# First attention in a function of its own: keys in two row groups, transposes and value products in runs of three or four chunks

### Which function is being tuned?

```python
q = _split_heads(q @ wq_k + wq_b, H)          # 16 heads, dh = 8
logits = jnp.einsum('bhqd,bhkd->bhqk', q, k) / jnp.sqrt(dh)
logits = logits + ((1.0 - mask) * -1000000000.0)[:, None, :, :]
attn = jax.nn.softmax(logits, axis=-1)
attn = attn * group_prob[:, None, :, :]
out = jnp.einsum('bhqk,bhkd->bhqd', attn, v)
return out.transpose(0, 2, 1, 3).reshape(...) @ wo_k + wo_b
```

### What does the change do?

The first attention gets a function of its own. The keys of a unit lie in two halves on two row groups of PE, with the same queries on both; PE turns three or four chunks, then takes the value products of the three or four before them; there are three transpose banks, shared with the turning of the output; ACT copies the chunks of a group before its exponential; the output bank is one instead of two and DVE, not ACT, reads it; POOL makes the mask term instead of DVE; the batches are written out, not looped, with an order that runs on across them; slots for probabilities go from 16 to 12.

```diff
+def weighed_attention(nc, kept, w, k_stack, v_rows, q_stack, x_rows, x_new_rows):
+    HALF = -(-S2 // 2)
+    CUTS = ((0, BANK), (BANK, HALF))
+    ORDER = (0, 1, 8, 2, 3, 9, 4, 5, 10, 6, 7, 11, 12)
+    GROUP = ((0, 3), (3, 6), (6, 9), (9, KT))
+    AHEAD = 8
+    NSLOT = 12
+    NPT = 8
+    TRING = 3
...
+        for q in range(4 * TSTEPS + 4):
+            step, j = divmod(q, 4)
+            if unit and not unit_late and q + AHEAD < TUNITS:
+                unit(q + AHEAD)
+            if turn and step < TSTEPS:
+                for pos in range(*GROUP[j]):
+                    turn(step * KT + pos)
+            if step and j == 1 and turn_o:
+                turn_o(step - 1)
...
+            if value and 0 < q <= 4 * TSTEPS:
+                was, i = divmod(q - 1, 4)
+                for pos in range(*GROUP[i]):
+                    value(was * KT + pos)
+            if unit and unit_late and q + AHEAD < TUNITS:
+                unit(q + AHEAD)
+            if step and j == 0 and collect:
+                collect(step - 1)
...
+            @block.tensor
+                def unit(n):
...
+                    if n:
+                        pe.wait_ge(masked, n)
+                    for n0, n1 in CUTS:
+                        for half in range(2):
+                            rows = slice(half * 64, half * 64 + ROWS)
+                            last = nc.tensor.matmul(s_ps[:, half, n0:n1], queries[rows, qt, h, :], keys[rows, h, n0:n1], start=True, stop=True)
...
+                walk(unit, turn, value, None, turn_o, rows, project)
...
+            @block.scalar
+                walk(unit, turn, None, None, None, rows, None, unit_late=True)
...
+            @block.vector
+                walk(unit, turn, None, collect, turn_o, None, project)
...
 def attention_phase(...):
+    if layer == 0:
+        return weighed_attention(nc, kept, w, k_stack, v_rows, q_stack, x_rows, x_new_rows)
```

More of the change, by code:

```diff
@@ L860, in _, with key_width, where, chunk_at @@
                     walk(unit, None, None, None, turn, None, project)
+def weighed_attention(nc, kept, w, k_stack, v_rows, q_stack, x_rows, x_new_rows):
+    ident, gates = kept["ident"], kept["gates"]
+    GT = 8
+    HALF = -(-S2 // 2)
+    WIDE = 2 * HALF
+    CUTS = ((0, BANK), (BANK, HALF))
+    ORDER = (0, 1, 8, 2, 3, 9, 4, 5, 10, 6, 7, 11, 12)
+    GROUP = ((0, 3), (3, 6), (6, 9), (9, KT))
+    NA, NV = GT, KT - GT
+    TSTEPS = B * STEPS
+    TUNITS = B * UNITS
+    AHEAD = 8
+    NSLOT = 12
+    NPT = 8
+    TRING = 3
+    FAR = 1e30
+    def key_width(kt):
+        return P if kt < KT - 1 else TAIL
+    def where(step):
+        b, s = divmod(step, STEPS)
+        return b, s // NG, s % NG
+    def chunk_at(n):
+        step, pos = divmod(n, KT)
+        return step, pos, ORDER[pos]
+    def by_act(kt):
+        return kt < GT
+    def outs(n):
+        step, pos, kt = chunk_at(n)
+        return step * (NA if by_act(kt) else NV) + sum(by_act(k) == by_act(kt) for k in ORDER[:pos]) + 1
+    def walk(unit=None, turn=None, value=None, collect=None, turn_o=None, rows=None, project=None, unit_late=False):
+        for n in range(AHEAD):
+            if unit:
+                unit(n)
+        for q in range(4 * TSTEPS + 4):
[7 more added lines that the diff above has]
+                turn_o(step - 1)
+            if step and j == 2 and step % NG == 0 and rows:
+                rows(step // NG - 1)
+            if step and j == 3 and step % NG == 0 and project:
+                project(step // NG - 1)
+            if value and 0 < q <= 4 * TSTEPS:
[6 more added lines that the diff above has]
+                collect(step - 1)
+    banks = []
+    walk(turn=lambda n: banks.append(("chunk", n)), turn_o=lambda n: banks.append(("o", n)),
+         rows=lambda n: banks.append(("rows", n)), project=lambda n: banks.append(("project", n)))
+    bank_number = {what: n for n, what in enumerate(banks)}
+    def bank_of(kind, i):
+        return bank_number[kind, i] % TRING
+    with ExitStack() as ctx:
+        c = Chip(nc, ctx, "attention0")
+        keys, queries = c.sb("keys", [P, H, HALF + 1], BF16), c.sb("queries", [P, QT, H, P], BF16)
+        values = c.sb("values", [P, NG, KT, 32])
+        mask, away = c.sb("mask", [P, S2], I32), c.sb("away", [P, QT, WIDE])
+        side, side_t = c.sb("side", [P, QT, GT * P]), c.sb("side_t", [P, QT, KT - GT, P])
+        prob = c.sb("prob", [P, NSLOT, WIDE])
+        lowest, total, inverse = c.sb("lowest", [P, UNITS]), c.sb("total", [P, UNITS]), c.sb("inverse", [P, UNITS])
+        turned_sb = c.sb("turned_sb", [P, NPT, BANK])
+        o_sb, o_rows, o_t = c.sb("o_sb", [P, P]), c.sb("o_rows", [P, P]), c.sb("o_t", [P, P])
+        wo, bo = c.sb("wo", [P, P]), c.sb("bo", [P, P])
+        x_old, x_new = c.sb("x_old", [P, QT, P]), c.sb("x_new", [P, QT, P])
+        s_ps, t_ps, o_ps = c.ps("s_ps", [P, 2, 2 * BANK]), c.ps("t_ps", [P, TRING, BANK]), c.ps("o_ps", [P, BANK])
+        weights_in, bias_made, o_cleared, pads_made = (c.sem(n) for n in ("weights_in", "bias_made", "o_cleared", "pads_made"))
+        keys_in = [c.sem(f"keys_in{g}") for g in range(NG)]
+        values_in = [c.sem(f"values_in{g}") for g in range(NG)]
+        queries_in, side_in, side_t_in, x_in, x_stored = (
+            [c.sem(f"{n}{q}") for q in range(QT)] for n in ("queries_in", "side_in", "side_t_in", "x_in", "x_stored"))
+        mask_in, away_made, x_ready = c.sem("mask_in"), c.sem("away_made"), c.sem("x_ready")
+        scored, masked, exped, weighted = (c.sem(n) for n in ("scored", "masked", "exped", "weighted"))
+        turned, out_by_act, out_by_dve, valued = (c.sem(n) for n in ("turned", "out_by_act", "out_by_dve", "valued"))
+        o_out, o_turned, inverse_made, o_normed = (c.sem(n) for n in ("o_out", "o_turned", "inverse_made", "o_normed"))
+        rows_turned, rows_out, projected, finished = (c.sem(n) for n in ("rows_turned", "rows_out", "projected", "finished"))
+        with nc.Block() as block:
+            @block.sync
+            def _(sp):
+                sp.dma_start(wo[:], w["wo0"]).then_inc(weights_in, 16)
+                sp.dma_start(bo[:], w["bo0"].partition_broadcast(P)).then_inc(weights_in, 16)
+                def load_mask(i):
+                    b, qt = divmod(i, QT)
+                    if i:
+                        sp.wait_ge(away_made, i)
+                    sp.dma_start(mask[:], w["mask0"][b, qt * P:(qt + 1) * P]).then_inc(mask_in, 16)
+                def load_queries(b, qt):
+                    if b:
+                        sp.wait_ge(scored, (b - 1) * UNITS + (qt + 1) * NG * HG)
+                    at = b * S + qt * P
+                    for half in range(2):
+                        sp.dma_start(queries[half * 64:half * 64 + ROWS, qt],
+                                     q_stack[0, :, :, at:at + P].rearrange("h r q -> r h q")).then_inc(queries_in[qt], 16)
+                def load_keys(b, g):
+                    if b:
+                        sp.wait_ge(scored, (b - 1) * UNITS + (NG + g + 1) * HG)
+                    h = g * HG
+                    for half in range(2):
+                        n0, n1 = half * HALF, min((half + 1) * HALF, S2)
+                        for term, parts in KRUNS:
+                            at = half * 64 + term * DH
+                            sp.dma_start(keys[at:at + parts * DH, h:h + HG, 0:n1 - n0],
+                                         k_stack[0, b, h:h + HG, 0:parts * DH, n0:n1].rearrange("h r s -> r h s")).then_inc(keys_in[g], 16)
+                def load_values(b, g):
+                    if b:
+                        sp.wait_ge(valued, ((b - 1) * STEPS + NG + g + 1) * KT)
+                    sp.dma_start(values[:, g], v_rows[0, b, g]).then_inc(values_in[g], 16)
+                def load_side(b, qt):
+                    if b:
+                        sp.wait_ge(weighted, (b - 1) * UNITS + (qt + 1) * NG * HG)
+                    sp.dma_start(side[:, qt], w["side"][b, qt * P:(qt + 1) * P, 0:GT * P]).then_inc(side_in[qt], 16)
+                def load_side_t(b, qt):
+                    if b:
+                        sp.wait_ge(out_by_dve, ((b - 1) * STEPS + (qt + 1) * NG) * NV)
+                    rows = slice(qt * P, (qt + 1) * P)
+                    sp.dma_start(side_t[:, qt, 0:KT - GT - 1],
+                                 w["side_t"][b, 0:(KT - GT - 1) * P, rows].rearrange("(k p) q -> p k q", p=P)).then_inc(side_t_in[qt], 16)
+                    sp.dma_start(side_t[0:TAIL, qt, KT - GT - 1], w["side_t"][b, (KT - GT - 1) * P:, rows]).then_inc(side_t_in[qt], 16)
+                def load_x(b, qt):
+                    if b:
+                        sp.wait_ge(finished, (b - 1) * QT + qt + 1)
+                    sp.dma_start(x_old[:, qt], x_rows[b * QT + qt]).then_inc(x_in[qt], 16)
+                def store(b, qt):
+                    sp.wait_ge(finished, b * QT + qt + 1)
+                    sp.dma_start(x_new_rows[b * QT + qt], x_new[:, qt]).then_inc(x_stored[qt], 16)
```

(225 more changed lines are left out.)

### What did one profiled run look like?

How to read it: one execution, slowest core, us unless ns; L and a number is a source line. 1 busy time by engine, 2 the same in 40 slices (tenths; PEclk the granted TensorE clock), 3 DMA queues, 4 the chain that set the end, 5 groups by cost and what they waited for, 6 DMA issues and landing times. The chain is left out here.

```text
span 3658.0 us, 85065 instructions
## 1 busy us (share of the span) xinstructions
PE 3051.3 (83%) x29797; PEld 1640.3 (45%) x29798; DVE 2289.5 (63%) x4549; ACT 2078.5 (57%) x2939; POOL 1507.4 (41%) x901
## 2 busy tenths in 40 slices
PE   7945999999999999999999999972695299997374
PEld 4622555555555555555555555542473023332253
DVE  5754766676676676676676667752465487873343
ACT  4534766676676676676676667740473156665111
POOL 4523555555555565555555555524203300100113
PEclk9976999999999999999999999985797589998587
DMA  6955212221221221221221222123112433321312
GB/s 210 312 178 112 57 42 65 69 55 46 72 52 40 72 55 44 65 59 39 67 57 42 64 69 51 41 67 115 49 52 74 119 68 65 64 56 32 95 49 66
DMA packets 269460, 274.80 MB, mean 75 GB/s; under 512 B 51224, under 2 KB 233016, under 8 KB 269112
## 3 DMA queue, kind: packets, MB, share of 16 engines
q1 hardware_dynamic: 255632, 240.65, 25.5%
q10 hardware_dynamic: 7360, 16.81, 1.5%
q0 software_dynamic: 6144, 12.60, 1.2%
HBM read 187.02 MB, written 82.34 MB: 74 GB/s over the span
## 5 line engine op out<-in xcount | busy, mean ns | idle before, releaser
L1079 POOL TENSOR_TENSOR attention_prob<-attention_prob,attention_side 128x1024 f32<-128x1024 f32 x512 | 1149.4, 2245 | 950.8 <-ACT attention_prob L1165 950.8
L1224 DVE CUSTOM_DVE_ANT_0 attention_prob<-attention_s_ps,attention_away 128x1601 f32<-128x1601 f32 x512 | 935.0, 1826 | 320.2 <-PE attention_s_ps L1101 296.2
L1120 PE MATMUL attention_t_ps<-ident,attention_prob 128*128 128x128 f32 (+1 forms) x6656 | 1113.6, 292 | 0.2 <-ACT attention_turned_sb L1176 0.2
L1176 ACT COPY attention_turned_sb<-attention_t_ps 128x512 f32<-128x512 f32 x1024 | 601.2, 587 | 618.5 <-PE attention_t_ps L1120 618.5
L1120 PEld LDWEIGHTS attention_t_ps<-ident,attention_prob 128*128 128x128 f32 (+1 forms) x6656 | 727.8, 144 | 359.1 <-issue 354.0
L1165 ACT ACTIVATE attention_prob<-attention_prob,attention_lowest 128x1601 f32<-128x1601 f32 x512 | 837.1, 1635 | 24.8 <-DVE attention_lowest L1224 24.8
L1139 PE MATMUL attention_o_ps<-attention_turned_sb,attention_values 128*8 128x128 f32 x13312 | 679.5, 277 | 3.6 <-DVE attention_turned_sb L1238 3.6
L1238 DVE TENSOR_TENSOR attention_turned_sb<-attention_t_ps,attention_side_t 128x512 f32<-128x512 f32 (+1 forms) x640 | 441.9, 690 | 282.4 <-PE attention_t_ps L1120 264.5
L1101 PE MATMUL attention_s_ps<-attention_keys,attention_queries 48*128 48x512 bf16 (+1 forms) x2048 | 462.2, 347 | 86.4 <-issue 42.8
L837 DVE CUSTOM_DVE_ANT_0 attention1late_waste<-attention1late_a_ps,attention1late_away 128x449 bf16<-128x449 f32 x512 | 298.3, 625 | 57.6 <-PE attention1late_a_ps L709 54.2
L800 ACT ACTIVATE attention1late_prob<-attention1late_b_ps 128x1024 f32<-128x1024 f32 (+1 forms) x256 | 261.8, 1023 | 115.8 <-PE attention1late_b_ps L740 109.1
(11 more groups left out here) (212 smaller groups left out, 2713.6 us busy)
## 6 DMA issues: line engine op xcount, KB each, us to landing
attention_mask<-in_mask SPq DMA_DIRECT2D x32, 800.5 KB, 5.0
k_stack<-context_part SPq DMA_DIRECT2D x48, 400.2 KB, 6.5
attention_keys<-k_stack SPq DMA_DIRECT2D x128, 150.1 KB
attention_side<-in_side SPq DMA_DIRECT2D x32, 512.0 KB, 6.2
v_rows<-context_v_stage SPq DMA_DIRECT2D x16, 832.0 KB, 5.8
attention_values<-v_rows SPq DMA_DIRECT2D x64, 208.0 KB, 2.5
attention_keys<-k_stack SPq DMA_DIRECT2D x128, 100.1 KB
context_ctx_t<-in_ctx_t ACTq DMA_DIRECT2D x14, 800.5 KB, 7.9
```

The source lines that it names most:

```text
L1079: nc.gpsimd.tensor_tensor(prob[:, slot, 0:GT * P], prob[:, slot, 0:GT * P], side[:, qt], ALU.mult).then_inc(weighted, 1)
L1120: last = nc.tensor.transpose(t_ps[0:m, (s * KT + pos) % NBANK, j * P:(j + 1) * P], prob[:, (s * HG + j) % NSLOT, kt * P:kt * P + m], ident[:])
L1176: nc.scalar.copy(turned_sb[0:m, (s * KT + pos) % NPT], t_ps[0:m, (s * KT + pos) % NBANK]).then_inc(out_by_act, 1)
L1224: nc.vector.tensor_tensor_reduce(prob[:, (s * HG + j) % NSLOT], scores(u), away[:, qt], 1.0, 3e38, ALU.add, ALU.min, lowest[:, u:u + 1]).t ...
```

### What were the times without the change?

| what | value |
|---|---|
| median of 3 executions | 3653.4 us (3652.9 to 3657.08) |
| profiled execution | 3659.76 us, its span 3658.0 us |
| first attention's scores on PE (L1101) | start 302.7 to 2411.5 us |
| 1250 to 1800 us, busy | PE 523.65, DVE 370.65, ACT 372.75, POOL 296.06 of 550 us; PE clock 0.95 |
| 1376 to 1388 us, within a batch | PE busy 12.00 of 12 us; PE clock 1.00 |
| 1388 to 1400 us, from one batch to the next | PE busy 7.06 of 12 us; PE clock 0.74 |
| ACT copies of chunks (L1176) | x1024, mean 587 ns |
| ACT reading its sum after an exponential | 0.19 us each |
| DVE mask and minimum (L1224) | x512, mean 1826 ns, then 0.08 us to read the minimum |
| DVE copies with the factor (L1238) | x640, mean 690 ns |
| POOL multiplication (L1079) | x512, mean 2245 ns |

### What did the forecast say?

PE bounds the first attention, with ACT the next floor at about 12.1 us a step. Gains of 175, 145 and 80 us sum to 400, less 15 given back: 3653 less 385 is 3268 us, range 3190 to 3390.

### What happened to the run time?

Faster: a run takes 15.1% less time than it did.

| | before | after |
|---|---|---|
| median | 3654.4 us (4 runs) | 3100.47 us (4 runs, 3097.75 to 3109.07) |
| ratio | 1 | 0.8488, 95% interval 0.847 to 0.8505 |
| profiled span | 3658.0 us | 3096.0 us |
| last output tile of the first attention made | 2442.7 us | 1888.8 us |
| from there to the end | 1215.3 us | 1207.2 us |

The kernel takes 15.1% less time. All of the gain, 554 us by the medians, lies in the first attention; what follows is unchanged code and takes as long as before to within 8 us.

What follows compares the result with a forecast made beforehand.

Steps and rivals of the forecast that it cites:

- given back: First attention's step: PE, DVE and ACT nearly level, so waits must show; 15 us taken off the summed gain.
- Runs: First attention's value products on PE: a further chunk in a run costs 0.21 instead of 0.34 us, about 145 us.
- Row groups: First attention's scores on PE: 801 columns streamed instead of 1601, about 0.45 us a unit; 0.34 times 512 units, 175 us.
- No break between batches: First attention's changes of batch: of 11 us at 15 changes half is counted as gain, 80 us.
- The floor by ACT: First attention's next floor: four exponentials with sums and eight copies, about 12.1 us a step; step put at 12.9 to 13.2.
- The way to slower: First attention: scores, minimum, exponential, copies become one chain, 4.2 us a unit, 2150 us; kernel 3685 us; slower 0.04.

### Why was the prediction wrong?

The kernel was forecast at 3268 us (3190 to 3390) and took 3100. The direction and the engine were right, the gain of 385 us was too small by 167 us.

The main cause of the measured outcome is that PE, which sets this stage, does the same matmuls in less time. In the changed kernel a step of four units and 13 chunks takes 12.01 us of it, before 15.25. Three parts bring the 552 us, undone one after the other:

| part | forecast | measured |
|---|---|---|
| transposes and value products in runs of three or four | 145 us | 245 us |
| scores on two row groups at once | 175 us | 165 us |
| no break between batches | 80 us | 142 us |
| given back, since ACT and DVE come near | 15 us | within the 245, about 50 |

**Runs: the step that failed most.** The forecast gave a gain in runs to the value products alone, from one place in the trace where two chunks' products stood side by side (16 instructions in 0.62 us, 8 in 0.41). It left the transposes at 0.58 us a chunk, at no gain, and gave no reason. But what a run saves is the change, and a change stands on both sides. With one chunk's transposes and one chunk's products in turn, and all else as in the changed kernel, the kernel took 3345.98 us instead of 3100.47, with 0.59 and 0.33 us a chunk from start to start; in runs these are 0.487 (without a wait) and 0.26. Added up over the stage from start to start, runs take 120 us off the products, where 145 were forecast, and 121 us off the transposes, where nothing was. Changing between kinds costs 0.11 to 0.14 us each time, and there are 17 fewer changes in a step.

The trace of the kernel before did show it, at one place. At its last change of batch the clock stayed full, and two chunks of transposes stood side by side there:

```profile
2323.64 1.09 PE L1120 MATMUL attention_t_ps<-ident,attention_prob 128*128 128x128 f32 x8
2324.97 0.66 PE L1120 MATMUL attention_t_ps<-ident,attention_prob 128*128 128x128 f32 x4 [0.24 <-ACT attention_turned_sb L1176]
2325.56 0.41 PE L1139 MATMUL attention_o_ps<-attention_turned_sb,attention_values 128*8 128x128 f32 x8
```

Eight transposes last 1.09 us there where four last 0.66, so a further chunk costs 0.43 instead of 0.58. The third chunk waits for a copy, because that kernel has two banks: its run of three takes 1.92 us, longer than three single chunks, and 1.46 with three banks. So the third bank, which did nothing for the order of single chunks, looks like what makes runs of three pay; runs with two banks in the changed kernel were not measured.

What the 0.11 to 0.14 us is was shown by giving the value products 128 weight columns instead of 8 in a column group: then the kernel in runs took 4125.63 us and the alternating one 4097.45. With both kinds on the whole array, alternating costs nothing, while the change from either to the scores on their row groups still costs 0.10 us. The Trainium skill's page "TensorEngine Tiling (Array Packing)", section "Tiling Modes", says that going from one tiling mode to another drains the engine, and going between tiles of one mode does not. The trace agrees: 0.11 to 0.14 us at a change of mode, while a further chunk's four products in four column groups take 0.22 us in all.

**Row groups: right.** Scores of 801 columns in two halves at once were forecast at 0.45 us a unit, from two matmuls in the second attention that started 0.20 us ahead of the next work, and took 0.44. On top of alternation this brought 165 us (3510.58 to 3345.98). With runs already there it brings only 123 us (one row group alone put back: 3223.61 us), since a faster PE meets the copies that free its banks.

**No break between batches: undersized.** The forecast took half of 11 us for each of 15 changes. With row groups and runs both undone, the kernel took 3510.58 us at the old step of 15.26 us, so the changes of batch were worth 142 us, nearly all of the 11 us. Writing out the batches of the old kernel, each still worked off before the next, brought 68 us of it (3584.44 us); the loop's idle time on PE, 42.8 us in 13 places, is the larger part of that. The rest goes only when batches run into one another: 2.9 us at each change for a chain of dependent small steps, and up to 4.1 us at each change where the clock was at half behind it. In the changed kernel the granted clock over the stage is 0.99, before 0.95.

**The floor by ACT: too high, and the price of waits didn't follow from it.** A step was put at 12.9 to 13.2 us where PE alone would take 12.6. Over 128 steps that is 35 to 75 us, but the sum gave back 15. The step came out at 12.01, below the forecast floor, since ACT's 12.1 us was a sum of durations (four exponentials with their sums and eight copies), and the durations overlap:

```profile
1400.47 1.64 ACT L1192 ACTIVATE attention_prob<-attention_prob,attention_lowest 128x1602 f32<-128x1602 f32 x1 [0.28 <-DVE attention_lowest L1230]
1402.01 0.19 ACT L1192 ACTIVATION_READ_ACCUMULATOR attention_prob<-attention_prob,attention_lowest 128x1 f32 x1
1402.10 1.05 ACT L1203 COPY attention_turned_sb<-attention_t_ps 128x512 f32<-128x512 f32 x2
1403.15 1.63 ACT L1192 ACTIVATE attention_prob<-attention_prob,attention_lowest 128x1602 f32<-128x1602 f32 x1
```

From one exponential to the next there are 2.68 us with both copies, 10.7 a step. DVE, put at 11.8 us, was busy 10.8 of 12. What was given back is mostly one wait: the weights of the fourth chunk in the run of four stand 0.37 us for the copy of its bank, and the run lasts 2.24 us in 97 of the 128 steps, where 1.91 us were measured without the wait. With some longer runs of three that is about 50 us, more than the 15 forecast.

**The way to slower: didn't occur.** Scores, minimum, exponential and copies as one chain of 4.2 us a unit would have shown as idle PE. PE's waits on DVE in the whole stage are 21.0 us in 10 places, nearly all of it as the stage starts (0.3 us from 340 us on).

### What carries over to other kernels?

Where matmuls of different tilings alternate on a busy PE, put those of one kind in runs, as long as banks and SBUF copies allow, and count the changes on both sides when estimating it: here 17 fewer changes a step at 0.11 to 0.14 us, with some 50 us of waits given back, took 245 us off 3346. Read PE's cost from start to start, for runs of several lengths; the mean duration of a matmul was the same before and after. And let loop iterations run into one another: the end of each batch cost about 9.5 us on a stage that otherwise hardly waited.

### What did the runs show of the hardware?

- A change between matmuls of the whole array and those of column groups cost 0.11 to 0.14 us on PE, with no wait in the trace; a change between transposes and whole-array products cost none, one from either to scores on row groups 0.10 us.
- Between two turns of the hardware loop PE stood 3.3 us on average (42.8 us in 13 places) with no releaser named in the profile, and writing the loop out brought 68 us in all.
- After the small dependent steps that end a batch the granted clock fell to 1.2 GHz, for some 7 to 14 us at 14 of 15 changes with the loop and for 3 to 10 us at 9 of 15 without it.
- ACT's reading of its sum has 0.19 us in the profile, but the next copy starts 0.09 us after it; two copies of 0.59 us in a row take 1.05.
